# Moving a step's last output product behind one more score product, and splitting the rotation on VectorE

**Profiler page.** The page is one execution under the profiler, slowest core; times in us unless marked ns, Lnnn a source line. Parts: engine busy times, 40 slices in busy tenths (PEclk is TensorE's granted clock), DMA queues, the critical chain, the costliest instruction groups (busy, mean ns, idle before and its releaser), DMA issues. The chain is left out here.

```text
span 1530.0 us, 22452 instructions
## 1 busy us (share of the span) xinstructions
PE 1347.6 (88%) x7500; PEld 1004.6 (66%) x7500; DVE 882.0 (58%) x2375; ACT 794.4 (52%) x1796; POOL 493.3 (32%) x483
## 2 busy tenths in 40 slices
PE   4799999999999998999998489999919979998888
PEld 2678778877788777887876364566517734443676
DVE  5666666666666666666664453011186376675564
ACT  3476766766767667676665231222214157666431
POOL 1552432533424425243240004111248212212450
PEclk9899999999999999999998769999959999999999
DMA  7110100100101001014200265354341000000301
GB/s 261 56 55 15 42 22 1 52 26 15 49 1 49 28 8 55 1 42 151 90 1 1 106 257 232 131 186 151 126 135 51 14 8 9 1 1 2 131 14 42
DMA packets 53620, 100.18 MB, mean 65 GB/s; under 512 B 7390, under 2 KB 15854, under 8 KB 53508
## 3 DMA queue, kind: packets, MB, share of 16 engines
q1 hardware_dynamic: 47667, 81.91, 15.9%
q0 software_dynamic: 5120, 16.78, 3.0%
q10 hardware_dynamic: 720, 0.06, 0.0%
HBM read 75.64 MB, written 23.09 MB: 65 GB/s over the span
## 5 line engine op out<-in xcount | busy, mean ns | idle before, releaser
L598 POOL TENSOR_TENSOR a_turned<-a_by_cos,a_by_sin 128x512 f32<-128x512 f32 x80 | 103.0, 1287 | 406.8 <-DVE a_by_sin L780 406.8
L738 ACT ACTIVATE a_probs<-a_probs,a_negmax 128x128 f32<-128x128 f32 (+3 forms) x256 | 143.1, 559 | 126.3 <-DVE a_negmax L797 125.1
L797 DVE CUSTOM_DVE_ANT_0 a_probs<-banks,shade 128x128 f32<-128x128 f32 (+3 forms) x256 | 124.5, 486 | 72.9 <-PE banks L101 69.4
L1766 DVE CUSTOM_DVE_ANT_0 banks<-banks,shade 128x128 f32<-128x128 f32 (+3 forms) x256 | 117.2, 526 | 58.4 <-PE banks L1640 58.4
L746 ACT ACTIVATE a_probs<-a_probs,a_rsum 128x128 f32<-128x128 f32 (+3 forms) x256 | 140.8, 550 | 0.0
L813 DVE TENSOR_TENSOR a_pt_lo<-banks,a_pt_hi 128x512 fp32r<-128x512 f32 x160 | 105.3, 682 | 35.4 <-ACT a_pt_hi L753 34.7
L99 PE MATMUL banks<-a_wo_hi,a_o_hi 128*128 128x512 f32 x256 | 107.7, 421 | 15.0 <-issue 15.0
L780 DVE TENSOR_TENSOR a_by_sin<-a_plain,a_table 64x512 f32<-64x512 f32 x160 | 119.2, 745 | 2.2
L604 POOL TENSOR_TENSOR a_qk_lo<-a_turned,a_qk_hi 128x512 fp32r<-128x512 f32 x80 | 105.5, 1322 | 25.1 <-ACT a_qk_hi L723 25.1
L807 DVE RECIPROCAL a_rsum<-a_rowsum 128x1 f32<-128x1 f32 x256 | 42.0, 164 | 121.3 <-ACT a_probs L738 118.1
L1711 ACT ACTIVATE a_probs<-banks 128x512 f32<-128x512 f32 (+1 forms) x192 | 83.9, 537 | 48.3 <-PE banks L1651 48.2
(11 more groups left out here) (324 smaller groups left out, 3353.9 us busy)
## 6 DMA issues: line engine op xcount, KB each, us to landing
a_raw<-in_chunks SPq DMA_DIRECT2D x72, 256.0 KB, 2.6
rows_in<-a_nought SPq DMA_DIRECT2D x64, 128.0 KB, 1.8
w<-in_w SPq DMA_DIRECT2D x16, 512.0 KB, 8.9
xs<-rows_in SPq DMA_DIRECT2D x32, 256.0 KB, 2.6
rows_out<-e_prod POOLq DMA_DIRECT2D x32, 256.0 KB, 2.6
wmod_first<-in_wmod SPq DMA_DIRECT2D x24, 256.0 KB, 8.8
k<-in_l_chunks SPq DMA_DIRECT2D x20, 256.0 KB, 5.1
w<-in_w SPq DMA_DIRECT2D x16, 256.0 KB, 9.2
```

What stands on the lines that cost most here:

```text
L598: pool.tensor_tensor(turned[:, n % 2, :], by_cos[:, :], by_sin[:, :], ALU.add).then_inc(s_["roped"], 1)
L738: act.activation(p_, p_, ACT.Exp, scale=-1.0, bias=negmax[:, n % ring:n % ring + 1], accum_out=rowsum[:, n % ring:n % ring + 1]).then_inc( ...
L797: dve.tensor_tensor_reduce(out=probs[:, unit % 2, h, 0:w], in0=score_banks[n % 3][:, 0:w], in1=g.shade[:, TT * P - w:], scale=-1.0, scalar ...
L1766: dve.tensor_tensor_reduce(out=unmasked, in0=unmasked, in1=g.shade[:, TT * P - w:], scale=-1.0, scalar=-NEG, op0=ALU.add, op1=ALU.min, acc ...
```

**Old kernel.**

- median of 3 runs: 1536.19 us (1532.34 to 1536.63)
- profiled execution, its span: 1531.75 us, 1530.0 us
- busy in the whole span: PE 88%, DVE 58%, ACT 52%, POOL 32%
- 90 to 765 us (first attention), mean of 45 us: PE 42.88, DVE 30.17, ACT 30.12, POOL 17.16
- PE waiting, 60 to 800 us, before L99: 15.5 us in 17 waits for L813; 11.4 us in 8 waits called "issue"
- granted TensorE clock, 90 to 765 us: 1.00

**Computes.**

```python
q = (x @ wq).reshape(B, T, H, HD).transpose(0, 2, 1, 3)    # H = 32 heads of 128
k = (x @ wk).reshape(B, T, KV, HD).transpose(0, 2, 1, 3)   # KV = 8
v = (x @ wv).reshape(B, T, KV, HD).transpose(0, 2, 1, 3)
q = q * cos + _rotate_half(q) * sin
k = k * cos + _rotate_half(k) * sin
k, v = jnp.repeat(k, rep, axis=1), jnp.repeat(v, rep, axis=1)   # rep = 4
scores = jnp.einsum('bhtd,bhsd->bhts', q, k) * (1.0 / np.sqrt(HD))
scores = jnp.where(mask, scores, -jnp.inf)                 # causal
att = jax.nn.softmax(scores, axis=-1)
out = jnp.einsum('bhts,bhsd->bhtd', att, v)
return out.transpose(0, 2, 1, 3).reshape(B, T, H * HD) @ wo
```

**Modification.** In block 1 of each step after the first, the output product of the last block of the step before stands behind the third score product and the first weighting product of its list, no longer behind the second score product. VectorE's rotation becomes two parts: the cosines 3 places behind the projection, the two halves of the sines 4 places behind it. GpSimd's sum still waits for the sines.

```diff
-OUT_AT = (1, 1, 1, 1)
+OUT_AT = (1, 2, 1, 1)
...
-            def rotate(op):
+            def cosines(op):
                 n = number(op)
                 dve.wait_ge(*evacuated(op))
                 if n:
                     dve.wait_ge(s_["roped"], n)
-                half = HD0 // 2
                 dve.tensor_tensor(by_cos[:, :], plain[:, n % 2, :], table[:, 0, :], ALU.mult)
+
+            def sines(op):
+                n, half = number(op), HD0 // 2
                 for a, z in ((0, half), (half, 0)):
                     last = dve.tensor_tensor(by_sin[z:z + half, :], plain[a:a + half, n % 2, :],
                                              table[a:a + half, 1, :], ALU.mult)
...
-                    "PROJ": [("rotate", 3)], "V": [("value", 3)], "OUT": [("add", 4)]}
+                    "PROJ": [("cos", 3), ("sin", 4)], "V": [("value", 3)], "OUT": [("add", 4)]}
```

More of the change, by code:

```diff
@@ L830, in add @@
                     dve.tensor_tensor(y, bank[:, :], y, ALU.add).then_inc(freed[bank_of(op)], 1)
-            run = {"rotate": rotate, "value": value_low, "max": mask_and_max, "inverse": inverse, "turned": turned_low,
+            run = {"cos": cosines, "sin": sines, "value": value_low, "max": mask_and_max, "inverse": inverse, "turned": turned_low,
                    "out": out_low, "add": add}
             lags = {"S": [("max", 1), ("inverse", 2)], "T": [("turned", 1)], "PV": [("out", 3)],
-                    "PROJ": [("rotate", 3)], "V": [("value", 3)], "OUT": [("add", 4)]}
+                    "PROJ": [("cos", 3), ("sin", 4)], "V": [("value", 3)], "OUT": [("add", 4)]}
             dve.wait_ge(begun.table_in, 16)
```

**Effect.** Slower: a run takes 5.4% more time than it did.

The kernel after takes 1617.03 us (median of 6 runs, 1612.62 to 1620.37) against 1535.12 us before (6 runs, 1530.88 to 1538.15): the ratio is 1.0540, with a 95% interval of 1.0519 to 1.0561. It is 82 us slower, and so 44 us above the forecast time and outside its range.

The account below looks back on a forecast made before the run. The prediction took TensorE to bound the first attention. To 1536 us it added 37.5 us, from about 26.5 us for the moved products and 11 us for the split, rounded to 1573 us, range 1550 to 1592.

Parts of the forecast that it names:

- 1.75 to 1.78 us per step: First attention, block 1: loss per step because the output product no longer covers the latency of the weighting product's low half.
- 26.5 us that the forecast put down for 15 steps: First attention, block 1: predicted total cost of the 15 moved output products, the last step's standing outside.
- the 1.43 us ahead of the output product: First attention, step without a value product: TensorE's wait at 330.13, put down to a transposed block's low half.
- 0.7 us per step for the later sines: Fourth block: sines, GpSimd's sum and ScalarE's copy come later by a low half; 0.7 us in each of 16 steps.
- a part would be paid back: Fourth block: the earlier first half was to return part of the split's 11 us; no size given.
- 11 us: Fourth block: predicted total cost of the rotation split, 0.7 us more in each of 16 steps.
- The sum: Whole kernel: 1536 + 37.5, rounded to 1573 us.
- The forecast's waits: First attention: about 26.5 us for the moved products and 11 us for the split.
- The other side: Whole kernel faster, at 1505 us by its strongest way; chance of faster 0.07.
- The strongest case for a faster kernel: Fourth-block waits end (20 us), the 1.43 us go in eight steps (11 us): 1505 us; faster 0.07.

**Why the prediction was right on the side and wrong in the size.**

**The main cause.** Both halves of the change lengthened a wait of TensorE for the low half of a transposed block, once per step each, and behind 14 of the 16 waits that came to some 3 us TensorE ran at its lower clock for a while. In the profiled executions the waits in the first attention grew by 45.9 us (53.8 to 99.7 us) and TensorE's busy time by 39.4 us (751.2 to 790.6 us), 85 us in all; by the medians the kernel lost 82 us. Most of the longer busy time is the clock's: by the granted clock of each microsecond, the lower level of 0.50 was in force for 20 us of the first attention before and for 82 us after, and 128x512 matmuls start 0.43 us apart there and 0.23 us apart at 1.00. That makes about 31 of the 39.4 us, an estimate from half of the difference; where the other 8 us come from is not shown.

**Right: the moved output product uncovers a latency.** It was said that the weighting product now ahead of the output product finds the low half of its transposed block missing, because ScalarE makes the high half behind its copy of a rotated head, and that this costs 1.75 to 1.78 us per step. In 14 steps the waits in block 1 add up to 33.8 us after against 11.4 us before: 22.4 us, 1.6 us a step. With the output product moved alone they grew by 25.7 us, against 26.5 us that the forecast put down for 15 steps. One reading was wrong, without harm to this sum: the 1.43 us ahead of the output product, in the kernel before, were no wait for a low half of a transposed block but for the low half of the weighted sums, the output product's own operand. Exchanging ScalarE's copy of the rotated head and its high half, with the output product moved alone, took the wait from 3.23 to 2.26 us in most of the steps without a value product and the kernel from 1574.87 to 1557.50 us. The Trainium skill, "TensorE: Matmul & The Clock Gate", section "Architectural detail: the array is 16× 32×32, not 1× 128×128", says that ScalarE's and VectorE's queues keep strictly to their order. This trace agrees: the high half, 0.58 us long, came behind the copy, which had itself waited 0.34 us for GpSimd's sum.

**Mis-sized: the split in block 3.** The split lets a low half go ahead of the sines; the forecast counted 0.7 us per step for the later sines, one low half's time, and said that a part would be paid back. In fact VectorE waits for ScalarE's high half (1.73 us) before it can start on that low half (0.69 us), and the sines stand behind both. In a step whose last wait in block 3 had been 1.23 us, ScalarE's copy waited 2.60 us for the sum and not 0.75 us, and TensorE's wait became 3.12 us. Over 15 steps the waits of block 3 grew from 16.5 to 37.5 us, 1.4 us a step, 21 us and not 11 us; the low half now made ahead of the sines gave back 0.35 us in the three steps that had waited 0.57 us for it.

**Missing: the clock.** The sum took the new idle time for the whole price, and all later matmuls at their old length. Behind a wait of 3.00 us the granted clock was 0.50 for about three microseconds, 1.2 GHz, and a 128x512 matmul took 0.63 us and not 0.39 us. That this has a price of its own is shown by the kernel after with its 16 long waits filled by matmuls of no use: 1589.68 us against 1617.03 us, with 17 us at the lower clock in the first attention and not 82 us, while the low halves came no earlier. The Trainium skill, "TensorE: Matmul & The Clock Gate", section "HAM oscillation — how this bites in real kernels", says that waits between groups of matmuls can bring the array back to half rate, so that each next group begins slowly. This trace agrees, with a mean granted clock of 0.95 after and 0.99 before, though not behind each wait. The forecast's waits alone, with block 3 at its measured size, would have made about 26.5 + 21 = 47.5 us. The clock's 31 us, by the estimate above, bring that to 78.5 of the measured 82 us.

**The other side did not come.** The strongest case for a faster kernel was that the low halves made ahead of the sines end the waits in block 3 and that the moved product's wait of 1.43 us goes. The waits in block 3 grew. The wait of 1.43 us did go, as the moved product's own operand was ready 2.3 us before TensorE went on in the step read from the trace; but the longer wait for the weighting product ahead of it took its place. Each half of the change loses alone: with the output product moved alone the kernel took 1574.87 us, with the rotation split alone 1576.79 us, each against 1533.77 us, and 41 + 43 us is the whole loss within 2 us.

**What to carry to other kernels.**

An operation that seems to wait for its operand may be what covers the latency of the next one: before moving it, look at when the operand of whatever takes its place is ready, and follow that operand through the lists of the engines that make it. An engine that works in order delays everything behind a part that waits, so a part split off and put later is priced by the longest chain behind it, not by its own length. A new idle time on TensorE is only the first part of the bill: read the granted clock behind waits of the same length in the trace, and price the matmuls after them at what they take there.

**What the runs showed of the hardware that had not been expected.**

Matmuls whose results are thrown away, put into waits, made the kernel faster by 27 us, since the granted clock behind these waits stayed at 1.00. A wait's length alone did not tell whether the clock would fall. Behind a wait of 3.06 us in the kernel after it stayed at 1.00. With the output product moved alone and the high half put first it fell to 0.50 after a wait of 2.26 us, 1.4 us after TensorE had gone on, and with the rotation split alone after one of 1.70 us, 1.2 us after TensorE had gone on. What decides between these cases was not tried.
